# Routing one round further ahead, whole rows halved in the pages, four pages of registers and tanh(g) first

### What does this kernel compute?

```
x = x + gnn25(layernorm(x), adj, ...)        # graph convolutions on the first 25 nodes
x = x + ffn_recurrent(layernorm(x), ...)     # a scan over the 256 positions
x = x + gnn(layernorm(x), adj, W, b, alpha)  # (D^-1/2 adj D^-1/2 + alpha I) x W^T + b
x = x + moe(x, gamma, beta, Wr, br, W1, b1, W2, b2)
```

### What does the change do?

Five places change.

*Recurrence.* PE's order of the gates becomes g, i, o, and with h2 the two matmuls of g come first; `g_ps` is given after them and `io_ps` at the end of the step. ACT takes the tanh of g first, then the sigmoids, whose instruction now tells DVE that the gates are ready.

*Routing order.* PE computes the logits of round 0 ahead of the loop; in it come the aggregates of F+2, the places of F, the projections of F+2, and the transposes and logits of F+1. ACT's loop is: evacuate the aggregates of F+2, tanh for F, normalise F+1, evacuate its transposes, split weights. DVE's is: route F, shift F+1, split weights, assign F, then residual and statistics of F+2.

*Rows.* ACT normalises straight into the staged row, in fp32; `xh`, `upper_half` and `lower_half` are gone. The page makes one fp32 transpose, ACT writes its upper f16 part, and a new `page_lower` on DVE writes the rest. Layer 1 waits for that (`xl_ready`).

*Registers and ring.* PE loads twelve registers every four pages, SP eight every eight pages. The ring of pages has seven buffers.

*Page order.* ACT evacuates page t+1 before the GELU of t. DVE does the lower half of page t+1 before that of the GELU of t.

```diff
-XR = 6
+XR = 7
 SKIP = 16384
+OFFS = 4
+ROWS = 8
...
-        xh = ring("xh", 2, [P, NT, D])
...
-                if t % 4 == 0:
-                    n = min(4, PAGES - t)
+                if t % ROWS == 0:
...
-                sp.dma_start(Xp[t % XR][:], xs_d[bass.ds(rows[t % 4], P), :]).then_inc(page_loaded[t % XR], 16)
+                sp.dma_start(Xp[t % XR][:], xs_d[bass.ds(rows[t % ROWS], P), :]).then_inc(page_loaded[t % XR], 16)
...
-                    pool.wait_ge(lo_ready, F + 1)
-                    pool.wait_ge(hi_ready, F + 1)
+                    pool.wait_ge(xh_ready, 2 * F + 2)
...
                         pe.wait_ge(h1_ready, t + 1)
-                        for q in (0, 1, 2):
+                        for q in (2, 0, 1):
                             for p in range(3):
                                 gate(q, p, h1)
                         pe.wait_ge(h2_ready, t + 1)
+                        for p in range(2):
+                            m = gate(2, p, h2)
+                        m.then_inc(g_ps, 1)
                         for q in (0, 1):
                             for p in range(2):
                                 m = gate(q, p, h2)
                         m.then_inc(io_ps, 1)
-                        for p in range(2):
-                            m = gate(2, p, h2)
-                        m.then_inc(g_ps, 1)
...
-                    m = tr(XT[u][:, i * P:(i + 1) * P], xh[F % 2][:, 4 * u + i, :], ident)
+                    m = tr(XT[u][:, i * P:(i + 1) * P], stg[F % NBUF][:, 4 * u + i, P:2 * P], ident)
...
-            for f in range(4):
+            for f in (0, 2):
                 aggregate(f)
+                aggregate(f + 1)
                 project(f)
+                project(f + 1)
             pe.wait_ge(brg_ready, 1)
             pe.wait_ge(mx_ready, 1)
             pe.wait_ge(tri_ready, 1)
             pe.wait_ge(wrg_ready, 1)
-            for F in range(NF):
-                if F:
-                    places(F - 1)
-                for u in range(2):
-                    normed_transpose(2 * F + u)
+
+            def score(F):
+                normed_transpose(2 * F)
+                normed_transpose(2 * F + 1)
+                logits(2 * F)
+                logits(2 * F + 1)
+
+            score(0)
+            for F in range(NF - 1):
                 if F + 2 < NF:
                     aggregate(2 * F + 4)
                     aggregate(2 * F + 5)
-                logits(2 * F)
-                logits(2 * F + 1)
+                places(F)
                 if F + 2 < NF:
                     project(2 * F + 4)
                     project(2 * F + 5)
+                score(F + 1)
...
-            PT = [PB[6 + i][:, 0:P].bitcast(F16) for i in range(2)]
+            PT = [PB[6 + i][:, 0:P] for i in range(2)]
...
-                halves = Xp[t % XR][:, P:2 * P].bitcast(F16)
-                for i in range(2):
-                    m = tr(PT[t % 2][:, i * P:(i + 1) * P], halves[:, i * P:(i + 1) * P], identh[:])
-                m.then_inc(xt_ps, 1)
+                tr(PT[t % 2], Xp[t % XR][:, P:2 * P], ident).then_inc(xt_ps, 1)
...
-                n = min(2, PAGES - t)
+                n = min(OFFS, PAGES - t)
...
-                if t % 2 == 0:
+                if t % OFFS == 0:
...
-                pe.wait_ge(xT_ready, t + 1)
+                pe.wait_ge(xl_ready, t + 1)
...
+                        act.wait_ge(g_ps, t + 1)
+                        av(GC[:, :, 0], g_bank[k][:, cols], ACT.Tanh, scale=1 / SC)
                         act.wait_ge(io_ps, t + 1)
-                        av(S[:, :, :, 1], io_v[k][:, :, cols], ACT.Sigmoid, scale=1 / SC)
-                        act.wait_ge(g_ps, t + 1)
-                        av(GC[:, :, 0], g_bank[k][:, cols], ACT.Tanh, scale=1 / SC).then_inc(gates_ready, 1)
+                        av(S[:, :, :, 1], io_v[k][:, :, cols], ACT.Sigmoid, scale=1 / SC).then_inc(gates_ready, 1)
...
-                if F >= 2:
-                    act.wait_ge(lo_ready, F - 1)
                 for i in range(NT):
-                    a = av(xh[k][:, i, :], tile[:, i, 0:P], ACT.Identity, scale=rs_m[k][:, i:i + 1], bias=nb_m[k][:, i:i + 1])
+                    a = av(tile[:, i, P:2 * P], tile[:, i, 0:P], ACT.Identity, scale=rs_m[k][:, i:i + 1], bias=nb_m[k][:, i:i + 1])
                     if i % 4 == 3:
                         a.then_inc(xh_ready, 1)
-
-            def upper_half(F):
-                act.wait_ge(xh_ready, 2 * F + 2)
-                av(hi_of(stg[F % NBUF]), xh[F % 2][:], ACT.Copy).then_inc(hi_ready, 1)
-                av(stg[F % NBUF][:, :, 2 * P + 2:], bc(kons[:, K_TOK + NT * F:K_TOK + NT * (F + 1)].unsqueeze(2), [P, NT, 2]), ACT.Copy).then_inc(tok_ready, 1)
+                av(tile[:, :, 2 * P + 2:], bc(kons[:, K_TOK + NT * F:K_TOK + NT * (F + 1)].unsqueeze(2), [P, NT, 2]), ACT.Copy).then_inc(tok_ready, 1)
...
+            normalise(0)
+            normed_evacuate(0)
+            normed_evacuate(1)
+            split_upper(0)
             for F in range(NF):
-                normalise(F)
-                upper_half(F)
-                if F:
-                    router_tanh(F - 1)
                 if F + 2 < NF:
                     aggregate_evacuate(2 * F + 4)
                     aggregate_evacuate(2 * F + 5)
-                normed_evacuate(2 * F)
-                normed_evacuate(2 * F + 1)
-                split_upper(F)
-            router_tanh(NF - 1)
+                router_tanh(F)
+                if F + 1 < NF:
+                    normalise(F + 1)
+                    normed_evacuate(2 * F + 2)
+                    normed_evacuate(2 * F + 3)
+                    split_upper(F + 1)
...
-                av(xT[t % 3][:], PB[6 + t % 2][:, 0:P].bitcast(F16), ACT.Copy).then_inc(xT_ready, 1)
+                av(xT[t % 3][:, 0:P], PB[6 + t % 2][:, 0:P], ACT.Copy).then_inc(xT_ready, 1)
...
-                gelu(t)
                 if t + 1 < PAGES:
                     page_evacuate(t + 1)
+                gelu(t)
                 gelu_upper(t)
...
-            def lower_half(F):
-                dve.wait_ge(hi_ready, F + 1)
-                v.tensor_tensor(lo_of(stg[F % NBUF]), xh[F % 2][:], hi_of(stg[F % NBUF]), ALU.subtract).then_inc(lo_ready, 1)
...
+            def rows(F):
+                residual(2 * F)
+                residual(2 * F + 1)
+                statistics(F)
+
+            rows(0)
             shift(0)
+            rows(1)
             for F in range(NF):
-                if F + 1 < NF:
-                    residual(2 * F + 2)
-                    residual(2 * F + 3)
-                    statistics(F + 1)
-                if F:
-                    assign(F - 1)
-                lower_half(F)
-                if F:
-                    split_lower(F - 1)
+                route(F)
                 if F + 1 < NF:
                     shift(F + 1)
-                route(F)
-            assign(NF - 1)
-            split_lower(NF - 1)
+                split_lower(F)
+                assign(F)
+                if F + 2 < NF:
+                    rows(F + 2)
...
+            def page_lower(t):
+                dve.wait_ge(xT_ready, t + 1)
+                v.tensor_tensor(xT[t % 3][:, P:2 * P], PB[6 + t % 2][:, 0:P], xT[t % 3][:, 0:P], ALU.subtract).then_inc(xl_ready, 1)
...
+            page_lower(0)
             for t in range(PAGES):
+                if t + 1 < PAGES:
+                    page_lower(t + 1)
                 gelu_lower(t)
                 if t >= 2:
```

20 lines of the change are left out of this document (7 added, 13 removed).

### What did one profiled run look like?

How to read it: one execution, slowest core, us unless ns; L and a number is a source line. 1 busy time by engine, 2 the same in 40 slices (tenths; PEclk the granted TensorE clock), 3 DMA queues, 4 the chain that set the end, 5 groups by cost and what they waited for, 6 DMA issues and landing times.

```text
span 981.1 us, 23652 instructions
## 1 busy us (share of the span) xinstructions
PE 766.7 (78%) x7705; PEld 515.8 (53%) x7705; DVE 610.1 (62%) x2933; ACT 437.2 (45%) x1595; POOL 305.2 (31%) x468
## 2 busy tenths in 40 slices
PE   0986898888788788888788678777248989999993
PEld 0864554444444444445444356666226666666662
DVE  6235777777777777777777635757625445555552
ACT  1123544444444444444444325445225556666652
POOL 5501122222122122112111114565733333343333
PEclk9995555555555555555555577676559889999997
DMA  5980111111111111111110062541222222222220
GB/s 143 185 245 6 39 33 39 39 34 37 37 32 38 37 32 37 37 33 37 40 40 27 27 194 92 161 137 66 82 81 59 59 70 80 77 81 76 78 65 6
DMA packets 78702, 66.70 MB, mean 68 GB/s; under 512 B 8541, under 2 KB 75364, under 8 KB 78612
## 3 DMA queue, kind: packets, MB, share of 16 engines
q1 hardware_dynamic: 71011, 52.65, 19.5%
q0 software_dynamic: 5984, 12.74, 3.7%
q10 hardware_dynamic: 1642, 0.49, 0.2%
HBM read 40.28 MB, written 27.32 MB: 69 GB/s over the span
## 4 chain that ended last, share of the span: by engine, by line
PE 40%; DVE 25%; ACT 14%; issue 9%; POOL 5%; DMA 4%; SPq 0%; DVEq 0%; POOLq 0%; ACTq 0%
PE pb L764 14%; DVE pb L1389 8%; ACT tanh_c L1063 5%; DVE h L1391 5%; ACT S L1059 5%; POOL xs_d L639 4%; DMA Xp<-xs_d 3%; PE pb L952 3%; PE pb L957 3%; PE pb L972 2%; ACT GC L1061 2%; PE pb L959 2%; PE pb L958 2%; PE pb L916 2%; PE pb L974 1%
## 5 line engine op out<-in xcount | busy, mean ns | idle before, releaser
L764 PEld LDWEIGHTS pb<-h,vp 128*128 128x128 bf16 x3840 | 142.0, 106 | 201.7 <-DVE h L1391 192.6
L764 PE MATMUL pb<-h,vp 128*128 128x32 f16 x3840 | 172.3, 190 | 64.0 <-DVE h L1391 48.1
L1553 DVE SCALAR_TENSOR_TENSOR glo<-Gl,pw,ghi 128x512 f16<-128x512 f32 x91 | 68.4, 752 | 122.9 <-ACT ghi L1180 122.9
L651 POOL DMA_INDIRECT out<-outb,out_i x91 | 89.5, 983 | 161.7 <-DVE outb L1565 158.4
L1059 ACT ACTIVATE S<-pb 128x64 f32<-128x64 f32 x256 | 58.7, 229 | 160.4 <-PE pb L764 158.1
L742 PE MATMUL pb<-xbuf,us 128*128 128x256 f32 x198 | 118.2, 703 | 0.0
L1389 DVE TENSOR_TENSOR_SCAN pb<-S,GC 128x64 f32<-128x64 f32 x256 | 76.8, 300 | 48.5 <-ACT GC L1061 39.2
L1174 ACT ACTIVATE Gl<-pb,pw 128x512 f32<-128x512 f32 x91 | 62.5, 687 | 96.0 <-PE pb L959 96.0
L1063 ACT ACTIVATE tanh_c<-pb 128x32 f32<-128x32 f32 x256 | 50.6, 198 | 93.7 <-DVE pb L1389 93.7
L1391 DVE SCALAR_TENSOR_TENSOR h<-S,tanh_c 128x32 f16<-128x32 f32 x256 | 49.1, 192 | 67.5 <-ACT tanh_c L1063 67.5
L639 POOL DMA_INDIRECT xs_d<-stg,slot x64 | 67.0, 1046 | 53.0 <-DVE slot L1482 36.3
(11 more groups left out here) (316 smaller groups left out, 1699.9 us busy)
## 6 DMA issues: line engine op xcount, KB each, us to landing
Xp<-xs_d SPq DMA_DIRECT2D x91, 130.0 KB, 2.1
adjn<-in_adj SPq DMA_DIRECT2D x32, 256.0 KB, 2.7
x_d<-x2s SPq DMA_DIRECT2D x33, 128.0 KB, 1.8
y_d<-ys SPq DMA_DIRECT2D x33, 128.0 KB, 1.8
yr<-y_d SPq DMA_DIRECT2D x16, 256.0 KB, 3.0
x2r<-x_d SPq DMA_DIRECT2D x16, 256.0 KB, 4.1
X<-in_x SPq DMA_DIRECT2D x4, 912.0 KB, 16.4
xs_d<-zrow SPq DMA_DIRECT2D x1, 3640.0 KB, 13.1
```

Source lines behind the costliest of these rows:

```text
L651: pool.indirect_dma_start(out_rows, bass.IndirectOffsetOnAxis(out_i[t % 4][:, 0:1], 0), outb[t % 4][:], None, bounds_check=B * T - 1, oob_ ...
L764: return mm(o, vp[p][:, q, :], h[:], start=False, stop=True, skip_group_check=True)
```

### How long did it take before?

| | us |
|---|---|
| median of 3 runs (lowest, highest) | 977.14 (975.81, 977.8) |
| the profiled run | 982.95 |
| its span in the trace | 981.1 |
| PE busy in the span | 766.7 (78%) |
| DVE busy | 610.1 (62%) |
| ACT busy | 437.2 (45%) |
| POOL busy | 305.2 (31%) |

### What happened to the run time?

The edit saved 5.7% of the run time.

The changed kernel takes 921.31 us (median of 4 runs, 920.45 to 922.57) against 977.47 (975.81 to 978.83) for the kernel before, measured beside it: a ratio of 0.9427, 95% interval 0.9407 to 0.9447, or 56 us less. The forecast was 904 with a range of 886 to 940: the sign and the order are right, the gain of 73 us was 17 us too large.

What follows compares the result with a forecast made beforehand. Bounds: the recurrence's chain of waits, the routing's chain through all engines, PE in the pages. Gains of 8 + 34 + 31 = 73 us take the profiled 982.95 to 910, or 904 for the median; range 886 to 940.

Steps and rivals of the forecast that it cites:

- Recurrence: Recurrence, gate order: g first takes 0.036 us off 224 of 256 steps, 8 us, bounds 0 to 20.
- the tail less two matmul slots: Recurrence step: tanh(g)'s 0.09 us leaves the chain, two matmul slots of 0.027 join it; net 0.036 us.
- First send: Routing: POOL's first send comes 7.4 us earlier, 4.0 from earlier transposes and 3.4 from DVE work moved behind slots.
- Pace of the sends: Routing: rounds fall from 16.6 to 11.9 us, first to last send spans 89.6 us, gain 26.4.
- So POOL is the bound: Routing: with slots ready, POOL's sends and rstd instruction set 11.9 us a round, PE close behind.
- Halving: Pages: one fp32 transpose replaces two f16 at PE cost within 0.05 us; DVE gains an operation of about 0.345.
- the cover: Pages: PE transposes page t+1 before layer 1 of t, giving DVE and ACT some 2 us to hide the halving.
- Registers: Pages: 23 loads of twelve registers take 0.9 us each and cost 1.4 us in all; before, pairs cost 24.
- the cover of 0.84: Pages: PE's matmul queue hides about 0.84 us of each register load, leaving 0.06 of 0.9.
- The rival by count: Pages: load time goes by register count, twelve take 2.34 us, PE stands 35 us in all; 937 us, chance 0.13.
- Ring and sum of the pages: Pages: seven buffers remove 9.0 us of DMA waits; all page changes bring 237.4 to 206, gain 31, bounds 13 to 36.
- the start at the lower clock: Pages: the low PE clock at the first pages stays and costs some 4 us.

Runs made afterwards that it cites:

- the run with three moves: Changed kernel with next round's shift inside DVE's routing, its normalising ahead of ACT's tanh, projections ahead of places on PE: 922.13 us.

### Why was the prediction right, and where it was not?

**Recurrence: right.** 8 us by the tail less two matmul slots; 8.5 in the trace, 9.4 with the gates alone. One reading in it was not: that one step in eight gains nothing. The median distance fell at each of the eight places of a group, by 0.029 to 0.037 us. So it is some 0.033 in nearly all of the 255 distances that makes the 8.5, where 0.036 in 224 had been worked out.

**First send: right in the sum, by luck in its parts.** 7.4 forecast, 7.2 found, and 7.4 given back by the loops of before. But up to the end of the first routing 6.2 us were won, where 4.0 had been worked out, and behind it only 1.0, where 3.4 had been. The weight splits, 1.1 us, stood behind the slots before and stand ahead of them now, and the places of round 0 wait on PE behind the aggregates of round 2:

```profile
585.44 0.39 DVE L1466 TENSOR_TENSOR place<-pb,oneh 128x224 f32<-128x224 f32 x1 [1.23 <-PE pb L871]
```

**Pace of the sends: wrong.** The step that failed is "So POOL is the bound", at 11.9 us a round. It took the removal of DVE's work ahead of the slots for the removal of the wait, and took the engines' amounts of work (under 10 of DVE, 9.1 to 12.84 of PE) for the only other bounds. POOL's need itself was right (a round of 11.8 in the run with three moves), and PE's clock rose as it had it, to 0.85 to 1.00 in the rounds with aggregation. What stood in its place are starts that come later than the inputs allow. In three of the four rounds of 12.7, DVE starts to route 1.4 to 2.2 us behind the last logits matmul by the trace. In the second round, ACT's evacuation starts 3.7 us behind its transposes. In the seventh, DVE waits 2.1 us in all for its own signals, and the logits take 3.42 us at a clock of 0.50, where they take 1.95 at 1.00. The low clock alone doesn't make the seventh round 14.0: with registers for two pages and with ACT's page order undone it took 12.8, at 0.50 too. The order of POOL's work matters for these starts, since with POOL's rstd instruction last DVE started 3.4 to 5.9 us behind the logits in five rounds, and these took 16.0 to 18.3 us. What delays them stays open. The term was 26.4 us, and 14.8 came. The bounds of the prediction, 20 to 37 for first send and pace together, just held the 22 found.

**Halving: right, by the order on ACT.** PE's cost is nothing that can be seen (0.28 for the fp32 transpose, as for the two), DVE's operation waits for nothing long, and layer 1 waited 1.4 us in all for it. But the prediction named PE's order as the cover; the run with ACT's old order shows that without the change of it the pages are 2.44.

**Registers: right for the load, too low for what is left of it.** 0.848 against 0.9. But the cover of 0.84 doesn't hide it: each load of twelve leaves 0.21 us, 4.6 for the 22 inside the pages, where 1.4 had been worked out. The rival by count is out for an aligned load; off the border it is what one gets (2.90, against its 2.34, or 3.0 at 0.25 for each register). The figure that the prediction weighed from the Trainium skill ("Runtime: NRT & Kernel Launch", section on instruction fetch), some 200 ns a register even in bulk, is near the unaligned load (240 ns) and far from the aligned one (71 ns); the page gives it for register loads that the runtime adds, and the table here lies in SBUF. (By that figure the sum would be 34.5 us worse and not 36, since 1.4 were in it already.)

**Ring and sum of the pages: right in the sum.** 31 forecast, 32.2 found. Two parts missed and cancelled: the registers left 3 us more, and the start at the lower clock, put at 4 us, cost next to nothing, since the first two intervals are 2.14 and 2.38. Undone one by one from the changed kernel, registers and ring cost 18.4 and 12.7 us, together 31, which is about what the pages gained. The 18.8 of ACT's order are no part of that gain: they are what the new operation costs where the order doesn't hide it. That order on the kernel before was not tried.

**From trace to median: wrong by 6.** 62.5 us in the traces are 56.2 in the medians. The profile of before came from a run at the top of the kernel's scatter (982.95; all its other runs lay between 973.85 and 982.66), and the prediction took its difference to the median, 5.8, off both sides alike. The changed kernel's profile lies 0.9 under its median. So part of what was read from the trace as waste must have been the waste of that run alone.

Of the 17 us between 904 and 921, 11.6 are the pace and nearly 7 this offset; the other lines of the table differ by less than 1.5 each.

### What carries over to other kernels?

A round in which no engine is full is a loop of waits. Taking out one of its links shows how much that link cost, not that the busiest engine's pace follows; before forecasting that pace, walk the loop that remains, edge by edge, in the new order.

Where a wait is hidden, name the order that hides it. Here a new operation cost nothing with one order of two ACT instructions, and 19 us with the other.

A gain read from one profile holds what that one run lost. If the profiled run stands far from the median, the part of the trace that differs from run to run (waits for DMA, spells at the lower clock) should be counted for less.

Before a difference between two traces is read as an effect in some stage, look how that stage scatters in kernels that have the same code there. Here the sends of one code took 100.0 to 105.6 us.

### What did the runs show of the hardware that was not expected?

**Register loads.** Twelve registers from an address on a border of 16 bytes (by the layout of the table; a trace shows no addresses) took 0.848 us, the same twelve 8 bytes further 2.90. In the kernel before, six took 0.83 and 1.51 in turn, from addresses 24 bytes apart.

**Less work on PE, a lower clock.** With half of the aggregation gone the granted clock was 0.60 to 0.75 in the five rounds that have it; in the five traces of the changed routing with all its work it was 0.70 to 1.00 in these rounds. They did not get shorter.

**Signals that come late.** DVE's routing, which waits for PE's signal alone, started up to 2.2 us (changed kernel) or 5.9 us (rstd instruction last) behind the end of the last logits matmul in the trace, during a run of POOL's sends or within 2 us of its end. In the kernel before, no signal of PE in the routing came more than 0.3 us behind its matmul. The trace of the changed kernel narrows down what it can be. First the chain of waits, then the timeline:

```profile
644.65 2.01 another core or an unknown queue
646.67 0.02 issue
646.69 0.24 DVE lg L1442
```

```profile
644.36 3.70 PE L828 MATMUL pb<-adjT,yr 128*128 128x256 f32 x16
...
646.78 0.60 ACT L1108 ACTIVATE hts<-pb 128x512 f32<-128x512 f32 x1 [2.64 <-PE pb L828]
```

The signal that releases DVE comes at 646.67, and DVE starts 0.02 us behind it, so DVE is not what is held. ACT's evacuation starts 0.09 us after DVE. Eight of the sixteen aggregation matmuls, 1.8 us of PE's work, lie between the logits and the signal that ACT waits for, so the logits cannot have ended just ahead of 646.67: it is their signal that came late. In the run with three moves in the routing DVE also waited 2.80 us, in the middle of a routing, for a signal of its own:

```profile
677.27 0.17 DVE L1452 CAST idx<-top_i 128x16 f32<-128x16 uint32 x1 [2.80 <-remote]
```

No rstd instruction of POOL is left by then, only sends. What delays the signals, no run here tells; a run with the rstd instruction ahead of all sends of a round was not tried.
